# GpSimd's causal mask and the split of the maxima change places at the start of a step

### What does this kernel compute?

```python
scores = jnp.einsum('bhqd,bhkd->bhqk', q, k) * scale
causal = jnp.triu(jnp.full((t, t), -jnp.inf, dtype=scores.dtype), k=1)
attn = jax.nn.softmax(scores + causal, axis=-1)
ctx = jnp.einsum('bhqk,bhkd->bhqd', attn, v_c)
out = jnp.einsum('bhtd,od->bhto', ctx, W_O)
```

### What does the change do?

In the GpSimd program the call of `split_max(u)` moves from the head of the quarter step to behind the masks. At kt = 0 the order was split, then mask of quarter 1 of the step before; now it is that mask, then the split. The masks of quarters 2 and 3 and of quarter 0 stay in their places. In the second layer, which has no masks, the order of the instructions stays the same. No instruction, wait or size differs.

```diff
                 for u in range(NG):
                     for kt in range(NT):
-                        if kt == 0:
-                            split_max(u)
                         if layer == 0:
                             mo, mu_ = (-1, NG - 1) if u == 0 else (0, u - 1)
                             if kt < NT - 1 and B.has(mo):
                                 mask(mo, mu_, kt + 1)
                             if kt == NT - 1 and B.has(0):
                                 mask(0, u, 0)
+                        if kt == 0:
+                            split_max(u)
                         if B.has(0) and layer == 1:
                             pool.wait_ge(s["exp_done"], B.count(64, 16 * u + 4 * kt + 4))
```

### Where does the old version spend its time?

One profiled execution on the slowest core, in us unless ns is written; L12 is line 12 of the kernel. 1 busy time (PEld: TensorE's weight loads), 2 busy tenths in 40 slices (PEclk: granted clock), 3 DMA queues, 4 the chain that ended last, 5 costly groups with the idle time before them and its releaser, 6 DMA issues.

```text
span 1697.2 us, 33267 instructions
## 1 busy us (share of the span) xinstructions
PE 1499.7 (88%) x11850; PEld 624.7 (37%) x11850; DVE 1378.8 (81%) x2538; ACT 1290.5 (76%) x2550; POOL 935.7 (55%) x1176
## 2 busy tenths in 40 slices
PE   4778888888888888888899999999999999999995
PEld 2644444444444444433233323233333323332331
DVE  2378888888888888888888898888888888889880
ACT  2258878878878787766788788888888888888884
POOL 2135555555555555554655655566556656565565
PEclk9879999999999999999999999999999999999998
DMA  8332332232222223322321223123321233122300
GB/s 289 63 57 76 76 73 76 76 73 79 76 75 74 78 64 74 81 63 49 79 70 51 57 53 68 57 51 57 64 66 51 48 64 74 51 58 48 67 15 19
DMA packets 133125, 116.41 MB, mean 69 GB/s; under 512 B 16856, under 2 KB 125664, under 8 KB 132960
## 3 DMA queue, kind: packets, MB, share of 16 engines
q1 hardware_dynamic: 126272, 100.64, 25.3%
q0 software_dynamic: 4096, 8.40, 1.5%
q10 hardware_dynamic: 2592, 5.24, 0.9%
HBM read 79.63 MB, written 33.55 MB: 67 GB/s over the span
## 4 chain that ended last, share of the span: by engine, by line
PE 53%; ACT 16%; DVE 14%; POOL 8%; issue 5%; DMA 3%; SPq 1%; DVEq 0%; POOLq 0%; ACTq 0%
PE pv_acc L639 16%; PE scores_transposed L655 13%; ACT probs L961 7%; PE scores_transposed L793 4%; PE scores_transposed L765 4%; PE scores_for_max L676 4%; DVE maxs L1171 3%; POOL x_between_layers L1259 2%; PE scores_for_max L801 2%; PE scores_for_max L705 2%; DVE maxs L1174 2%; POOL probs L1315 1%; DVE maxs L1202 1%; ACT xn L862 1%; POOL parts L1242 1%
## 5 line engine op out<-in xcount | busy, mean ns | idle before, releaser
L961 ACT ACTIVATE probs<-scores_transposed 128x512 f32<-128x512 f32 x1664 | 909.0, 600 | 178.3 <-PE scores_transposed L655 170.5
L655 PE MATMUL scores_transposed<-stacks 62*128 62x512 bf16 (+3 forms) x2048 | 583.5, 346 | 50.5 <-ACT probs L961 34.8
L639 PE MATMUL pv_acc<-probs,vals 128*32 128x512 f32 (+3 forms) x4096 | 469.3, 530 | 49.3 <-POOL probs L1315 25.4
L1341 POOL TENSOR_TENSOR probs<-probs,near_bias 128x512 f32<-128x512 f32 x256 | 329.6, 1290 | 327.0 <-ACT probs L961 326.1
L1171 DVE TENSOR_REDUCE maxs<-scores_for_max 128x2 f32<-128x1024 f32 x325 | 390.7, 1221 | 77.0 <-PE scores_for_max L676 76.3
L655 PEld LDWEIGHTS scores_transposed<-stacks 62*128 62x128 bf16 x2048 | 155.5, 94 | 603.8 <-ACT probs L961 304.0
L676 PE MATMUL scores_for_max<-stacks 60*128 60x512 bf16 x1024 | 328.7, 384 | 11.4 <-DVE maxs L1171 9.1
L1174 DVE TENSOR_REDUCE maxs<-scores_for_max 128x1 f32<-128x512 f32 x374 | 245.9, 684 | 16.1 <-PE scores_for_max L676 12.0
L680 PE MATMUL scores_for_max<-stacks 60*128 60x512 bf16 (+3 forms) x1024 | 248.9, 312 | 10.9 <-DVE maxs L1199 6.1
L1202 DVE TENSOR_REDUCE maxs<-scores_for_max 128x1 f32<-128x512 f32 x256 | 175.4, 685 | 82.4 <-PE scores_for_max L692 80.0
L1315 POOL TENSOR_SCALAR_AFFINE_SELECT probs<-probs 128x512 f32<-128x512 f32 x256 | 159.6, 638 | 76.7 <-ACT probs L961 76.4
(11 more groups left out here) (131 smaller groups left out, 1982.8 us busy)
## 6 DMA issues: line engine op xcount, KB each, us to landing
stacks<-parts_scratch SPq DMA_DIRECT2D x768, 64.0 KB
parts_scratch<-parts SPq DMA_DIRECT2D x64, 384.0 KB, 2.6
x_tile<-in_L_attn_x_dram SPq DMA_DIRECT2D x16, 256.0 KB, 2.8
probs<-in_fc_B_dram ACTq DMA_DIRECT2D x1, 4096.0 KB, 19.5
stage_a<-in_fc_A_T_dram SPq DMA_DIRECT2D x1, 4096.0 KB, 16.8
stacks<-mT SPq DMA_DIRECT2D x256, 4.0 KB
x_res<-in_L_attn_x_dram SPq DMA_DIRECT2D x16, 256.0 KB, 3.3
x_tile<-x_between_layers SPq DMA_DIRECT2D x16, 256.0 KB
```

The lines of the kernel that those rows point to most:

```text
L639: last = mm(acc[VW * j:VW * j + VW, q0:T], columns[:, first:first + VW], probs[:, row, column:column + width], start=(kt == 0 and pu % PAI ...
L655: last = mm(st[:, bank, column:column + T - q0], ks[p][rows, h, P * kt:P * kt + P], qs[p][rows, h, q0:T], start=True, stop=True)
L961: fn(probs[:, row, :], st[:, B.use(("st", u, number)).bank, :], ACT.Exp, scale=SCALE).then_inc(s["exp_done"], 1)
L1341: g.tensor_tensor(diag, diag, near_bias[:, kt, :].unsqueeze(1).broadcast_to([P, G, P]), ALU.mult).then_inc(s["emul_pool"], 1)
```

### How fast was the old version?

| | |
|---|---|
| median of 3 runs | 1710.07 us (1704.68 to 1724.67) |
| profiled execution, its own time | 1698.95 us |
| its span in the trace | 1697.2 us |
| TensorE matmuls busy | 1499.7 us, 88% |
| VectorE busy | 1378.8 us, 81% |
| ScalarE busy | 1290.5 us, 76% |
| GpSimd busy | 935.7 us, 55% |
| share of the chain that ended last | TensorE 53%, ScalarE 16%, VectorE 14%, GpSimd 8%, issue 5% |

### What was expected?

TensorE bounds the first layer, GpSimd leading one stretch per body; 0.7 us a body for about 12 bodies, perhaps half for three more, gives 9 us, 8 after absorption, on 1710: 1718 us, range 1706 to 1727.

### What happened to the run time?

New time over old: 1.0064, so slower.

The changed kernel takes 1717.84 us (median of 20 runs, 1706.35 to 1731.54) against 1709.18 us before (20 runs, 1698.32 to 1728.06): the ratio is 1.0064, with a 95% interval of 1.0040 to 1.0087. It is slower, by about 9 us going by the medians and 11 us going by the ratio.

What follows compares the result with a forecast made beforehand.

Steps and rivals of the forecast that it cites:

- the sum of 0.7 us a body: First-layer bodies: GpSimd's later start at step 1 (0.35 to 0.4 us) plus later end at step 2 (0.3 us).
- where the change acts: GpSimd leads from step 1's residual addition to step 2's mask; the change touches both ends, 0.7 us a body.
- steps 0 and 3: Heads of these steps: no cost; at step 0 the mask fits into GpSimd's 0.70 us wait for VectorE's maxima.
- the start of the stretch: Head of step 1: the split falls between two masks, so the GpSimd-led stretch starts 0.35 to 0.4 us later.
- the end of the stretch: Head of step 2: split ends later, transpose (0.22 us) and its latency stand ahead of the product: 0.3 us more.
- earlier masks that release products: Masks made earlier release products held by GpSimd, some 0.3 us a body; part of the not-slower case, 1706 us.
- Step 3: nothing either: Head of step 3: the swapped order costs no time there.

### Why was the prediction right in its time and wrong in its sum?

The main cause of the loss has two parts. GpSimd's later work costs 0.30 us in each body of the first layer, and it makes TensorE wait a little longer for the accumulator at the head of step 3 (2.12 us in place of 1.87), behind which TensorE's clock then falls in 11 of 14 bodies in place of 4. The body grew by 0.74 us in the profiled executions, so about 0.44 us of it is the clock. With five matmuls of no use put in that wait the clock stayed up in every body, the changed kernel fell from a steady 44.38 us a body to 42.86 us, and the unchanged one came to 42.56 us.

- **The time.** 1718 us was forecast and 1717.84 us measured; slower by under 1% was forecast and the ratio is 1.0064. That the sum of 0.7 us a body met the measured 0.74 is luck: two terms of the sum were too large, and the clock, which has no term in it, made up for them. With 0.36 us, which the two terms measured, in place of 0.7 the same sum would have given some 5 us in place of 9, about 1715 us.
- **Right: where the change acts.** GpSimd leads a stretch from the head of step 1 to the head of step 2; the split, which used to fit in its idle time, now stands in the way at the start, and the transpose of the maxima comes later at the end. Both steps cost time when swapped alone with the clock held up (0.25 and 0.11 us). At steps 0 and 3, which no run swapped alone, there is no sign of a further cost by GpSimd's order itself: steps 1 and 2 alone sum to 0.36 us, all four steps together give 0.30.
- **Missized: the start of the stretch, forecast at 0.35 to 0.4 us, measured 0.25.** The estimate started from the residual addition at 418.23 us and put it behind masks ending at 418.57. From the first mask to the addition the distance grew by only 0.28 us (1.36 to 1.64), because GpSimd's instructions follow each other a few hundredths of a microsecond closer than their durations added up: the mask of 0.64 us from 416.73 is followed by the split at 417.31, and mask, split and mask add up to 1.70 us where the addition starts after 1.64.
- **Missized: the end of the stretch, forecast at 0.3 us, measured 0.11.** The estimate put the transpose and its latency ahead of the product. In the trace of the changed kernel the transpose starts at 428.66 and the product at 428.67: it does wait behind the transpose, but not for the 0.22 us that the transpose takes. From the first mask of the stretch on, the product came 0.33 us later than before, and 0.28 us of that were already there at the addition, so the end added 0.05 us.
- **Did not come true: earlier masks that release products.** The way to no loss that was named, 0.3 us a body gained by masks made earlier, does not show where the stretch ends. There the mask was done at 428.07 us, 0.45 us ahead of the split, and the product still started at 428.67, behind the transpose.
- **Wrong: "Step 3: nothing either".** It is true of GpSimd's split there, but TensorE's clock falls at that step. Counted from the first mask at the head of step 1, ScalarE's copy of the accumulator came 0.33 us later (18.70 to 19.03 us) and TensorE's last matmul ahead of the wait 0.08 us later (17.36 to 17.44), so the wait grew by 0.25 us. Behind it, in nine of the 11 bodies, the product took 1.93 or 1.94 in place of 1.06 us, and in one of them the next matmul of 512 columns took 0.60 in place of 0.39. A body with this costs 44.38 - 42.86 = 1.52 us more. The prediction has no term for the clock; it went by one body at full clock, and four bodies in the trace of before already had the low clock behind this wait.
- **The wait is enough by itself.** A ScalarE copy of 128x32 ahead of the copy of the accumulator, with GpSimd as before, made the wait 2.03 to 2.05 us in 12 of 14 bodies, the low clock came in 11 of 14 and the mean period was 44.06 us. In the times that loss is not resolved (ratio 1.0025, 0.9993 to 1.0057). With the swap at step 2 alone the wait was 2.01 us, the low clock came in 13 of 14, and the kernel took 1710.52 us, ratio 1.0040 (1.0005 to 1.0076).

The Trainium skill, page "TensorE: Matmul & The Clock Gate", section "What's actually happening", says that "the default state is throttled, and activity releases the throttle". The traces agree in that each of these falls came around the end of that wait, from 0.3 us before to 1.6 us after TensorE took up work again, and that work of no use in the wait (0.84 us left idle in place of 1.87) kept it up in all 14 bodies.

What stays open: behind waits of 1.82 to 1.87 us the clock fell in 4 of 8 bodies of the kernel before and held in the others; what tells these bodies apart wasn't tried. The length of a wait does not settle it alone: behind a wait of 2.64 us for a DMA, at the head of step 2 in the changed kernel with work in the other wait, the clock held. The share of the clock, 0.44 of 0.74 us, rests on one profiled execution of each kernel, and a few single bodies in them have DMA waits as well; by means over 13 periods the plain part is 0.38 us and the clock's 0.36. The whole executions point the same way: in 31 of the unchanged kernel on one chip the mean granted clock goes from 0.978 in the fastest (1687.38 us) to 0.958 in the slowest (1725.33 us). Its median there is 0.972, and 0.967 with the swap at step 2 alone or with ScalarE's extra copy; the changed kernel's is 0.9655 in the 20 executions of the main comparison, and both kernels have 0.981 or more with the matmuls of no use.

### What carries over to other kernels?

When a change makes TensorE wait 0.1 to 0.2 us longer in a place where it already waits near 2 us in each round, as here, read the granted clock behind that wait in every round of the trace before the lateness is priced; one round at full clock is not the steady state. A sum that goes by one body must first be held against the periods of all bodies. Where a wait can't be shortened, a few matmuls of no use in it, in a bank that is claimed anyway, may be worth more than the lateness itself: here 0.9% for the kernel before (ratio 0.9912).

### What did the runs show of the hardware?

- Adding work made the kernel faster: five matmuls for nothing in each of 15 bodies gave a ratio of 0.9912 (0.9877 to 0.9947).
- At the head of step 3 a wait of TensorE of 2.11 or 2.12 us was followed by the low clock in all 11 cases of the changed kernel, waits of 1.30 and 1.67 us in none of 3, and waits of 1.82 to 1.87 us in the kernel before in 4 of 8. Where ScalarE's extra copy or the swap at step 2 alone made the waits 2.01 to 2.05 us, it was followed by the low clock in 23 of 24 cases. A wait of 2.64 us for a DMA elsewhere in the body was not (granted clock 1.00 in the 4 us behind it), and in one of 5.68 us the clock fell (0.50 from 428 to 434 us).
- With the low clock in each body the period is very regular: 44.36 to 44.43 us over eight bodies, while the kernel before, with the low clock in some, goes between 42.0 and 45.3 us.
